# Reciprocal roots of the normalisations: powers on GpSimd in place of Newton steps on VectorE

### Which function is being tuned?

```python
# attention: k and v are normalised over hd = 8 channels of each of 16 heads
k = layernorm(k, kn_g, kn_b); v = layernorm(v, vn_g, vn_b)
kv = einsum('bhqd,bhqe->bhde', k, v) / Q * temperature + attn_bias
att = q @ kv + x
y = gelu(att @ p1_w.T + p1_b) @ p2_w.T + p2_b + x
x = layernorm(x + y)                      # over 128 channels, no gain
x = layernorm(x + moe(x))                 # 6 of 64 experts, and a shared one
# layernorm: (x - m) / sqrt(mean((x - m)^2) + 1e-5)
```

### Which lines change?

The mean is taken by a scale on ScalarE's squares (8 ** -0.5 or 128 ** -0.5). GpSimd adds epsilon and raises to the power -0.5, both as operations of two tensors with a constant tile as the second. Keys and values are done in four calls of 32 columns, behind steps 4, 5, 6 and 7; the LayerNorms in one call of 8 columns behind step 22. The eleven VectorE operations of each Newton call are gone.

```diff
+        QUARTER = NK // 4
+        eps_t, half_t = sb("eps_t", [P, QUARTER]), sb("half_t", [P, QUARTER])
...
         POOL_AT = dict(
-            rest_kn=(10, BEHIND))
+            kv_roots_0=(4, BEHIND), kv_roots_1=(5, BEHIND), kv_roots_2=(6, BEHIND),
+            kv_roots_3=(7, BEHIND), rest_kn=(10, BEHIND), ln_roots=(22, BEHIND))
...
-        KV_ROOTS = {(5, AMID): (0, 0), (5, BEHIND): (1, 2), (6, AHEAD): (3, 3), (6, AMID): (4, 4),
-                    (6, BEHIND): (5, 5), (7, AMID): (6, 6), (7, BEHIND): (7, 7),
-                    (8, AHEAD): (8, 8), (8, AMID): (9, 9), (8, BEHIND): (10, 10)}
-        LN_ROOTS = {(22, AMID): (0, 0), (22, BEHIND): (1, 3), (23, AMID): (4, 5),
-                    (23, BEHIND): (6, 6), (24, AHEAD): (7, 9), (24, AMID): (10, 10)}
...
-                act.activation(kv_sq[:, t, :], kv[:, t, :], ACT.Square).then_inc(s["ksq"], 1)
+                act.activation(kv_sq[:, t, :], kv[:, t, :], ACT.Square, scale=HD ** -0.5)\
+                    .then_inc(s["ksq"], 1)
...
+            def roots(c, ready, at, done):
+                w = c.stop - c.start
+                pool.tensor_tensor(var[:, c], ssq[:, c], eps_t[:, 0:w], ALU.add).then_inc(ready, 1)
+                pool.wait_ge(ready, at)
+                pool.tensor_tensor(rs[:, c], var[:, c], half_t[:, 0:w], ALU.pow).then_inc(done, 1)
+
+            def kv_roots(n, quarter):
+                pool.wait_ge(s["ksum"], 2 * n + quarter // 2 + 1)
+                roots(slice(quarter * QUARTER, (quarter + 1) * QUARTER), s_vkv,
+                      4 * n + quarter + 1, s_rkv)
+
+            def ln_roots(n, first, last):
+
+                if not last:
+                    pool.wait_ge(s["csq"], n + 1)
+                if not first:
+                    pool.wait_ge(s["zsq"], n - 1)
+                roots(LN1 if first else LN2 if last else LNS, s_vln, n + 1, s_rln)
...
             rest_piece(0)
+            for quarter in range(4):
+                kv_roots(0, quarter)
             rest_piece(1)
             rest_kn(0)
             rest_piece(2)
             rest_piece(3)
             rest_piece(4)
+            ln_roots(0, True, False)
             rest_piece(5)
...
-            def rsqrt(call, c, means, begin, end):
-
-
-                v, y, r = var[:, c], rs[:, c], tmp[:, c]
-                for step in range(begin, end + 1):
-                    if step > 0:
-                        dve.wait_ge(s_newton, call * NEWTON + step)
-                    if step == 0:
-                        for cols_of, size in means:
-                            last = dve.tensor_scalar(var[:, cols_of], ssq[:, cols_of], 1.0 / size,
-                                                     EPS, ALU.mult, ALU.add)
-                    elif step == 1:
-
-                        last = dve.tensor_scalar(y.bitcast(i32), v.bitcast(i32), -0.5,
-                                                 float(0x5f3759df), ALU.mult, ALU.add)
-                    elif step % 3 == 2:
-
-                        last = dve.scalar_tensor_tensor(r, y, -0.5, y, ALU.mult, ALU.mult)
-                    elif step % 3 == 0:
-                        last = dve.tensor_tensor(r, r, v, ALU.mult)
-                    else:
-                        last = dve.scalar_tensor_tensor(y, r, 1.5, y, ALU.add, ALU.mult)
-                    last.then_inc(s_newton, 1)
...
             def normalise_kv(n, half):
-                dve.wait_ge(s_newton, roots_done(2 * n))
+                dve.wait_ge(s_rkv, kv_roots_done(n, half))
```

More of the change, by code:

```diff
@@ L129, in post_ln_block @@
         LNS = slice(NK, NK + 2 * NT)
-        ssq, var, tmp, rs = [sb(n, [P, NK + 2 * NT]) for n in ("ssq", "var", "tmp", "rs")]
+        ssq, var, rs = [sb(n, [P, NK + 2 * NT]) for n in ("ssq", "var", "rs")]
+        QUARTER = NK // 4
+        eps_t, half_t = sb("eps_t", [P, QUARTER]), sb("half_t", [P, QUARTER])
         kn = sb("kn", [P, NT, 4 * C + 4], f32r)
@@ L200, in post_ln_block @@
         s = {n: sem("s_" + n) for n in names}
-        s_newton = sem("newton_steps")
+        s_vkv, s_vln = sem("kv_vars_done"), sem("ln_vars_done")
+        s_rkv, s_rln = sem("kv_roots_done"), sem("ln_roots_done")
         s_gate, s_up, s_silu, s_prod, s_scaled, s_hhi, s_hlo, s_down = [
@@ L216, in chunks_done, with kv_roots_done @@
             return b * NS + (step + 1)
-        NEWTON = 11
-        def roots_done(call):
-            return NEWTON * (call + 1)
+        def kv_roots_done(n, half):
+            return 4 * n + 2 * (half + 1)
         usual = [step for step in range(NS) if step not in SPARE]
@@ L609, in square_y @@
                     last = act.activation(z[:, tok], A[2][:, tok], ACT.Square,
-                                          accum_out=ssq[:, NK + k:NK + k + 1])
+                                          scale=C ** -0.5, accum_out=ssq[:, NK + k:NK + k + 1])
                 last.then_inc(s["zsq"], 1)
@@ L614, in square_y, with norm_2 @@
                     .then_inc(s["zcopy"], 1)
-            def norm_2(b, call, tiles=NT):
-                act.wait_ge(s_newton, roots_done(call))
+            def norm_2(b, tiles=NT):
+                act.wait_ge(s_rln, b + 3)
                 act.wait_ge(s["zcopy"], b + 1)
@@ L665, in square_cen @@
                     last = act.activation(xn_tok[:, k, :], A[1][:, k * P:(k + 1) * P], ACT.Square,
-                                          accum_out=ssq[:, c:c + 1])
+                                          scale=C ** -0.5, accum_out=ssq[:, c:c + 1])
                 last.then_inc(s["csq"], 1)
             def norm_1(n):
-                act.wait_ge(s_newton, roots_done(2 * n + 1))
+                act.wait_ge(s_rln, n + 1)
                 for k in range(NT):
@@ L697, in between @@
                     if ACT_AT["norm_2"] == here:
-                        norm_2(b - 1, 2 * n if last else 2 * n + 1)
+                        norm_2(b - 1)
                 if not last:
@@ L788, in _ @@
             square_y(NB - 1)
-            norm_2(NB - 1, 2 * NB + 1, NT // 2)
+            norm_2(NB - 1, NT // 2)
         @block.gpsimd
@@ L817, in batch @@
                     here = (step, BEHIND)
+                    if POOL_AT["ln_roots"] == here:
+                        ln_roots(n, first, last)
                     if not last:
+                        for quarter in range(4):
+                            if POOL_AT[f"kv_roots_{quarter}"] == here:
+                                kv_roots(n, quarter)
                         if POOL_AT["rest_kn"] == here:
@@ L837, in _ @@
             pool.memset(masked[:, :, E:E + 2], PAD).then_inc(s_ones, 1)
-            pool.wait_ge(s_ones, 7)
+            pool.memset(eps_t[:, :], EPS).then_inc(s_ones, 1)
+            pool.memset(half_t[:, :], -0.5).then_inc(s_ones, 1)
+            pool.wait_ge(s_ones, 9)
             pool.affine_select(out=centre_f[:, :], in_=centre_f[:, :], compare_op=ALU.not_equal,
@@ L867, in _ @@
             batch(NB - 1, 1, False, True)
+            ln_roots(NB + 1, False, True)
         @block.vector
@@ L1123, in between @@
                 n = b + 1
-                if here in LN_ROOTS:
-                    ln_rstds(n, first, last, *LN_ROOTS[here])
                 if last:
@@ L1137, in between @@
                     sum_squares(n, 1)
-                if here in KV_ROOTS:
-                    kv_rstds(n, *KV_ROOTS[here])
                 if DVE_AT["normalise_kv_0"] == here:
@@ L1244, in _ @@
             sum_squares(0, 1)
-            kv_rstds(0, 0, NEWTON - 1)
             normalise_kv(0, 0)
@@ L1276, in _ @@
             centre_piece(1)
-            ln_rstds(0, True, False, 0, NEWTON - 1)
             down_mean(2)
@@ L1293, in _ @@
             hidden_lo(NB - 1, NS - 1)
-            dve.wait_ge(s["zsq"], NB)
-            rsqrt(2 * NB + 1, LN2, [(LN2, C)], 0, NEWTON - 1)
-            dve.wait_ge(s_newton, roots_done(2 * NB + 1))
+            dve.wait_ge(s_rln, NB + 2)
             dve.wait_ge(s["zcopy"], NB)
```

### What does the profiler show before the change?

The page is one execution under the profiler, slowest core; times in us unless marked ns, Lnnn a source line. Parts: engine busy times, 40 slices in busy tenths (PEclk is TensorE's granted clock), DMA queues, the critical chain, the costliest instruction groups (busy, mean ns, idle before and its releaser), DMA issues.

```text
span 785.3 us, 11495 instructions
## 1 busy us (share of the span) xinstructions
PE 696.3 (89%) x3049; PEld 542.0 (69%) x3049; DVE 657.6 (84%) x1268; ACT 428.3 (55%) x867; POOL 422.8 (54%) x287
## 2 busy tenths in 40 slices
PE   7669889898998889897998989978898979989994
PEld 6557667676776667675776767756676857768873
DVE  6888987989888988879879898879888898787675
ACT  4335457454765457554664547544575546645653
POOL 4535556546554565536564556534656455646662
PEclk8987999999999999999999999999999999999998
DMA  6320000000010000000001000000000000000000
GB/s 220 103 70 1 0 15 0 1 1 1 1 28 2 0 2 1 28 2 0 1 0 28 0 0 1 27 3 0 0 0 27 1 0 1 0 15 0 1 5 23
DMA packets 7159, 11.90 MB, mean 15 GB/s; under 512 B 576, under 2 KB 4672, under 8 KB 7104
## 3 DMA queue, kind: packets, MB, share of 16 engines
q1 hardware_dynamic: 6816, 11.04, 4.4%
q10 hardware_dynamic: 288, 0.30, 0.2%
HBM read 9.25 MB, written 2.10 MB: 14 GB/s over the span
## 4 chain that ended last, share of the span: by engine, by line
issue 56%; POOL 22%; DVE 9%; PE 9%; ACT 2%; POOLq 1%; DMA 1%; DVEq 0%; ACTq 0%; SPq 0%
POOL work L800 21%; DVE work L887 1%; POOL kn L804 1%; DVE tmp L946 1%; PE y_ps L325 1%; DMA xt<-x_t_in 1%; ACT hid_hi L592 1%; POOLq L796 1%; PE y_ps L326 1%; DVE left L1100 1%; PE y_ps L327 1%; PE up_ps L327 1%; PE gate_ps L325 1%; PE gate_ps L326 0%; PE up_ps L325 0%
## 5 line engine op out<-in xcount | busy, mean ns | idle before, releaser
L800 POOL TENSOR_TENSOR work<-work,comb 128x512 f32<-128x512 f32 x255 | 377.7, 1491 | 314.2 <-DVE work L887 290.3
L901 DVE TENSOR_TENSOR hid_lo<-work,hid_hi 128x512 fp32r<-128x512 f32 x264 | 260.8, 988 | 65.6 <-ACT hid_hi L592 64.5
L592 ACT CAST hid_hi<-work 128x512 fp32r<-128x512 f32 x264 | 164.2, 622 | 221.3 <-POOL work L800 215.3
L887 DVE TENSOR_TENSOR work<-work,up_ps 128x512 f32<-128x512 f32 x248 | 168.7, 680 | 20.7 <-ACT work L583 6.4
L583 ACT ACTIVATE work<-gate_ps 128x512 f32<-128x512 f32 x248 | 147.9, 596 | 42.3 <-PE gate_ps L327 41.5
L325 PE MATMUL y_ps<-hid_hi,moe_hi 128*128 128x512 f32 x264 | 111.1, 421 | 49.4 <-ACT hid_hi L592 47.2
L325 PEld LDWEIGHTS y_ps<-hid_hi,moe_hi 128*128 128x128 f32 x264 | 49.9, 189 | 84.1 <-ACT hid_hi L592 67.5
L327 PE MATMUL y_ps<-hid_hi,moe_lo 128*128 128x512 f32 x264 | 105.2, 399 | 0.0
L326 PE MATMUL y_ps<-hid_lo,moe_hi 128*128 128x512 f32 x264 | 104.7, 397 | 0.0
L325 PE MATMUL up_ps<-xn_hi,moe_hi 128*128 128x512 f32 x248 | 100.2, 404 | 4.5 <-DVE work L887 4.3
L325 PE MATMUL gate_ps<-xn_hi,moe_hi 128*128 128x512 f32 x248 | 99.0, 399 | 0.0
(11 more groups left out here) (179 smaller groups left out, 905.4 us busy)
## 6 DMA issues: line engine op xcount, KB each, us to landing
work<-moe_w_in SPq DMA_DIRECT2D x9, 704.0 KB, 4.1
xt<-x_t_in SPq DMA_DIRECT2D x8, 256.0 KB, 2.7
out<-z_out SPq DMA_DIRECT2D x8, 256.0 KB, 2.3
shared<-proj_in SPq DMA_DIRECT2D x1, 352.0 KB, 3.2
row<-rows_in ACTq DMA_DIRECT2D x1, 288.0 KB, 5.6
col<-cols_in ACTq DMA_DIRECT2D x1, 7.0 KB, 3.4
```

What stands on the lines that cost most here:

```text
L592: act.copy(hid_hi[step % R][:, :], hid[step % R]).then_inc(s_hhi, 1)
L800: pool.tensor_tensor(hid[step % R], prod[step % R], comb[:, :], ALU.mult).then_inc(s_scaled, 1)
L887: dve.tensor_tensor((hid if step == 0 else prod)[step % R], silu[step % R], banks(side, step)[1][:, :], ALU.mult).then_inc(s_prod, 1)
L901: dve.tensor_tensor(hid_lo[step % R][:, :], hid[step % R], hid_hi[step % R][:, :], ALU.subtract).then_inc(s_hlo, 1)
```

### How fast was the old version?

| what | value |
|---|---|
| time, median of 3 (lowest to highest) | 792.91 us (790.02 to 794.6) |
| span of the profiled execution | 785.3 us |
| TensorE matmul, busy | 696.3 us (89%) |
| VectorE busy | 657.6 us (84%) |
| ScalarE busy | 428.3 us (55%) |
| GpSimd busy | 422.8 us (54%) |
| mean granted TensorE clock | 0.973 of full speed |

### What happened to the run time?

New time over old: 1.133, so slower.

The changed kernel takes 896.62 us (median of 4 runs, 895.36 to 898.61) against 791.46 us (789.86 to 794.6) for the kernel before on the same chip. The ratio is 1.133, with a 95% interval of 1.128 to 1.137. It was forecast at 776 us.

What follows compares the result with a forecast made beforehand. It took TensorE as the limit in steady batches, but VectorE in the key and value roots' stretch. Gains of 14 + 2 + 1 = 17 us led from 792.9 to about 776 us, 762 to 793 us in 8 of 10 cases.

Steps and rivals of the forecast that it cites:

- the sum of 17 us gained: Whole kernel: 14 us in seven batches, 2 ahead of the loop and 1 at the end, from 792.9 to about 776 us.
- the favourable case: GpSimd before its product: an addition and a power on 32 columns fit if they take up to about 1.5 us.
- The forecast of the slow side: Four root steps: a power of 3 us or more makes each about 4.5 us, near 815 us; chance of slower 0.14.
- The waits of about 1.5 us ahead of the product: GpSimd waited 1.47 us before its product and worked 1.28 us; the wait was taken as room for addition and power.
- In the seven batches with attention: Seven batches of overlapped attention: 2.0 us saved per batch, for both normalisations together, 14 us.
- the stretch of the key and value roots: From 626.56 to 639.09: VectorE limits, TensorE would limit again after the change, so at most 2.2 us comes back.
- The second normalisation: From 581.38 to 592.57: TensorE busy 10.90 of 11.19 us, so removing Newton steps gives back only about 0.3 us.
- Ahead of the loop: Before the loop: roots follow the weight split on GpSimd instead of a Newton step standing 3.18 us behind it; about 2 us gained.
- At the very end: Kernel's end: ScalarE waited 1.74 us for the last Newton chain; addition and power on four columns return about 1 us.
- The move of the roots to GpSimd: Experiment rival: two more GpSimd instructions at each of four steps, waits and traffic beside VectorE keep time above 850 us.
- a block of VectorE: VectorE beside GpSimd: hid_lo already stretches to 1.79 us beside GpSimd's product, and the powers will lengthen such overlaps.
- neighbouring powers: Experiment rival: three buffers absorb a single long operation, only powers at neighbouring steps cost; within 10 us of no powers.

### Why was the prediction wrong?

**The main cause.** The power on GpSimd is slow, about 159 ns for each column of 128 partitions, and it stands in GpSimd's list ahead of the product by the router's weight that every one of the 33 expert steps of a batch needs. A call on 32 columns lasts 5.45 us. Four in a row made GpSimd's round 6.96 us in steps that had taken 3.1. With nothing changed but this operation, to a multiplication of the same tensors (which leaves the keys' and values' roots uncomputed), the kernel fell from 896.6 to 752.0 us: 144.7 us are what the power costs, 87% of its extra run time of 165.9 us, and the rest of the change, with these roots left out, is 41 us faster than the kernel before (792.98 us, measured beside it).

**The step that failed** was the condition under which the sum of 17 us gained was made: that an addition and a power on 32 columns would take up to about 1.5 us and fit in the time that GpSimd waited for its product. No row of the kernel before showed a power, the prediction said so, and still took the favourable case as the likeliest. The two together measured 5.8 us, close to four times that room. Four calls for 128 columns are 21.8 us of power; one Newton operation on all 128 columns took 0.29 us, and a whole Newton call about 4. VectorE was spared 75.6 us of work, and the powers and additions cost GpSimd about 204 us.

**The forecast of the slow side was right in kind and too small.** The prediction gave being slower by over 0.5% a chance of 0.14, and said for that case that a power of 3 us or more would make each of four steps about 4.5 us long, 5 us more per batch, and the time 815 us. The mechanism is what happened, at 7.0 us a step and about 14 us more per batch. The size of the power, and the chance given to it, were the miss. The start was missing from that sum too: ahead of the loop the four powers ran end to end, and the first product came at 84.5 us against 63.5 us with multiplications, 21.0 us for 4 x 5.2 us of power.

**How much of a power reaches the end** follows from steps 5 to 10 of a middle batch: 14.6 us with multiplications, 17.6 with a power on 8 of each 32 columns, 31.8 with it on all 32. From the first to the second each call grew by about 1.5 us and the four of them by 6, and half of that was absorbed in these steps. From the second to the third each grew by 3.6 us (2.23 to 5.79), 14.2 together, and the steps grew by as much. Over the whole kernel more of the short power is paid: its extra run time is 32 x (1.646 + 0.247 - 0.264) = 52.1 us and the time grew by 32.2 (784.19 against 751.96), 62% of it. By the spans 6.5 us of that lie ahead of the loop and 4.1 in each of the seven batches, of which steps 5 to 10 hold 3.0; why the rest of a batch takes 1.1 us more is open. The waits of about 1.5 us ahead of the product that the prediction counted on as room thus held only part of an operation of 1.64 us; that the chain from product to rounding to remainder grows with it is the likely reason, which no run isolates.

**The rest of the sum was too small as well.** The prediction expected 17 us from everything but the power's price; with the multiplication in its place 41 us were measured (37.4 by the two profiled spans). By those spans:

- In the seven batches with attention 14 us were expected, and 27.2 came back, 3.9 a batch. Removing Newton steps from the stretch of the key and value roots gave 2.5 us in steps 5 to 10, where the prediction had 2.2 at most. The second normalisation gave 1.0 us in steps 22 to 25, where 0.3 had been read off TensorE's idle time. That reading was too strict: after the change TensorE is busy for all of the 10.12 us of the same steps, with 47 recorded matmuls in place of 49, so the 10.90 us that it was busy before were no lower bound. A window without idle time can hold work put off from earlier steps; that this is the reason was not tested. The remaining 0.4 us of a batch was not traced.
- Ahead of the loop 2 us were expected, and 7.6 came. The kernel with Newton steps back for keys and values alone already has 5.6 of them, and they belong to the first LayerNorm, whose roots were done 6.0 us earlier: its chain of four columns took 8 us on VectorE, two of the operations over 3 us each beside GpSimd's weight split. The prediction had counted only one such operation, that of the keys and values (3.18 us).
- The last batch gained 2.5 us, of which the prediction had nothing. At the very end ScalarE's wait for the roots fell from 1.74 to 0.92 us, close to the 1 us expected, but the time from the last product to the end stayed at about 12 us in the kernel with multiplications.

**Rivals that fell.** The move of the roots to GpSimd, with two more instructions at each step, is not the cause: with the power made a multiplication all of that was kept, and the kernel was faster than before. Nor is it a block of VectorE, which the prediction expected too (that powers would lengthen its operations as GpSimd's product does): in the changed kernel VectorE's remainder takes 0.69 us beside the power, and its waits of over 5 us end with ScalarE's rounding, so with GpSimd's product. Nor are neighbouring powers the trouble: with two of four the loss was 70.8 us, half of 144.7. Nor is TensorE's clock. Its granted clock had a mean of 0.74 in the stretch of the four powers, between its levels of 1.2 and 2.4 GHz, and its matmuls went from 0.39 to 0.63 us there; but it had been idle before that (in one step 2.82 us, then matmuls of 0.39 us, and only after them those of 0.63), and GpSimd is busy for 27.59 of the stretch's 27.83 us, which are four of its rounds. The fall is a consequence.

The useful part of the change is the LayerNorms'. With that alone the kernel took 775.97 us, ratio 0.982 (0.975 to 0.989): a power on 8 columns, 1.64 us, and an addition in place of eleven operations on VectorE. Ahead of the loop, where the call has four columns, two of the eleven lasted 3.20 and 3.04 us and the power 1.02.

### What carries over to other kernels?

Before an operation moves to an engine on which the profile has never shown it, ask for its price by column and work out a bad price as seriously as a good one: here 32 columns of power took as long as some 3.8 of the products of 512 columns that they delayed. An operation on an idle-looking engine is paid for the most part if it stands ahead of a link that every step needs: here 87% of a power of 5.45 us, and 62% of one of 1.64 us at the same four places. An operation that is priced by column suits small tensors: the power paid on the 8 columns of the LayerNorms and lost on the 128 of keys and values.

### What did the hardware show unexpectedly?

The power is linear in columns, with about 0.37 us besides: 1.01, 1.64 and 5.45 us on 4, 8 and 32. A multiplication of the same form on 32 columns takes 0.26 us, so the price is the operation's and not the form's.

The power does not hold VectorE up, though GpSimd's ordinary operations do. With the power running from 627.42 to 632.86 us, the remainder on VectorE, which has two inputs in SBUF, started at 627.81 and took 0.69 us; the same instruction took 1.79 us beside GpSimd's product in the kernel before, and 1.08 to 1.77 us in this one (those that start at 648.68 and 650.89 us). In the seven batches with attention the trace has 28 remainders that start with more than 4.5 us of a power still to run, and each takes 0.68 or 0.69 us. The Trainium skill, "SBUF — State Buffer", section "SBUF: two separate sides", has VectorE and GpSimd share a port pair as an exclusive lock for the whole instruction, for a VectorE operation with two SBUF inputs beside a GpSimd one that reads SBUF. The traces agree for the product, and for the weight split in the second of the two operations of over 3 us on four columns, which has two inputs (the first has one). They disagree for the power, which also reads SBUF: by that rule the remainder would have waited for the power's end at 632.86 and lasted about 5.7 us, an estimate, and the measurement decides. Why the power differs is open.

So some of the small Newton operations were dear. Over the kernel before, the operation of line 946 had a mean of 492 ns and a median of 280 over its three shapes, and single ones took 3.18 us on 128 columns and 3.04 us on four beside GpSimd's weight split, where others of the same shapes took 0.29 and 0.16 us.
